# Routing nine row tiles inside the last two attention batches, computing the first patch rows directly, and reading part of a table without accumulation

### Which function is being tuned?

```python
# h: 8 batches x 164 rows x 192; the first 36 rows of a batch are image patches, the other 128 text
h = concat([einsum('bnd,ed->bne', patches(x), proj_w) + proj_b + pos, txt])
# attention, 12 heads
xn = layernorm(layernorm(h)) * ln_w
Q = xn[:, None] * W_qk[None, :, None]                      # keys are the queries
attn = softmax(causal(Q @ Q.T / sqrt(192)))
out = attn @ (xn[:, None] - mean(wte, axis=0))             # wte: 50257 x 192
h = h + (out / arange(1, 165)[:, None]) merged @ W_o.T
# switch MoE, 16 experts, at most 64 rows per expert and batch
n = rmsnorm(layernorm(h)) * ffn_ln_w
e = argmax(n @ w_router); keep = rank of the row within (batch, e) < 64
y = relu(n @ wi[e]) @ wo[e] if keep else n
h = h + layernorm(h) + max(softmax(n @ w_router)) * y
```

### What was edited?

- Row tiles are ordered 0 to 5, the first two packed text tiles, 6, 7, the third text tile. The first nine form routing stage 0, whose norms, transposes, logits and ranks are issued between the instructions of batches 6 and 7; two tiles are left for stage 1.
- The last six of the 28 table chunks are read into a buffer of the expert weights by ordinary transfers, one per batch, and reduced by VectorE in four pieces per batch; 20 accumulations instead of 26 are issued, three per batch. The table's mean is formed at the start of batch 6.
- The zero fill of the scatter buffer is issued after the last accumulations but one, not early.
- Patch rows of batches 0 and 1 come from one product each with the rows as output; the others keep the transposed way. Text rows of these two batches have a transfer of their own, and all of these have a bound on the packet length. The first weighted factors are made by ScalarE instead of VectorE.
- Warming matmuls: 17, 3 and 28 stand where 14, 16 and 56 stood; the bursts of 8, 12 and 14 around batch 0 and of 5, 8 and 5 in batches 6 and 7 are gone, and 12 stand behind the last ranks.

```diff
+ORD = [0, 1, 2, 3, 4, 5, NBATCH, NBATCH + 1, 6, 7, NBATCH + 2]
+GROUPS = [(0, 8), (8, 9), (9, 10), (10, 11)]
+STAGE = [(0, 9), (9, SLOTS)]
...
-            sp.dma_start(H[IMG:128, 0:NBATCH, :], txtA).then_inc(txt_in, 16)
+            sp.dma_start(hB[:], txtB).then_inc(hb_in, 16)
+            sp.dma_start(H[IMG:128, 0:2, :], txtA[:, 0:2, :], max_dma_last_dim=EMB * 4).then_inc(txt_in, 16)
+            sp.dma_start(H[IMG:128, 2:NBATCH, :], txtA[:, 2:NBATCH, :], max_dma_last_dim=6 * EMB).then_inc(txt2_in, 16)
...
+            sp.dma_start(mat32, cst2_d[:, C_MAT:NCST2]).then_inc(mat_in, 16)
+            plain_loads(sp)
+            for w in wte_in:
+                sp.wait_ge(w, 16 * ((WCHUNKS - WPLAIN) // WBUF - 1))
             sp.wait_ge(zero_ready, 1)
...
+                for n in range(WPLAIN):
+                    if n:
+                        sp.wait_ge(plain_used, 4 * n)
+                    sp.dma_start(plain, wv[:, WCHUNKS - WPLAIN + n, :]).then_inc(plain_in, 16)
...
             def iteration(b, i, r):
                 normalise(b, range(3, SPR))
                 for k in range(4):
-                    if more:
-                        add_wte(4 * b + 4 + k, k % 2, 2 * b + 1 + k // 2)
+                    if r is not None and k < 3:
+                        add_wte_nth(i, r + k)
...
+            def embed_rows(b):
+                for k in range(6):
+                    last = mm((bT[1], bS[1])[b][0:IMG, 0:EMB], pat_sb[:, k, b * IMG:(b + 1) * IMG], pw_sb[:, k, :], k == 0, k == 5)
+                last.then_inc(tok_ready, 1)
...
+            for h in range(HEADS):
+                last = nc.scalar.activation(AwA[:, 0, h, :], zT[:, 0, 0:SA], ACT.Copy, scale=w2[:, 0, h:h + 1])
...
+            def plain_sum(b, k):
+                dve.wait_ge(plain_in, 16 * (b + 1))
+                q = slice(k * EMB // 4, (k + 1) * EMB // 4)
+                nc.vector.tensor_reduce(psums.rearrange("p (n e) -> p n e", e=EMB)[:, ds(b, 1), q].rearrange("p n e -> p (n e)"),
+                                        plain.rearrange("p (r e) -> p e r", e=EMB)[:, q, :], X, ALU.add).then_inc(plain_used, 1)
...
+            b = NBATCH - 2
+            t_low(b, 0)
+            t_low(b, 1)
+            wo_sum(NBATCH - 3)
+            plain_total()
+            slot_total(0)
+            residual_b(0)
+            slot_total(1)
+            residual_b(1)
+            row_max(b, 3)
+            row_max(b, 4)
+            mean()
...
+            row_stats(0, 3)
+            t_low(b, 3)
+            row_factor(LAST, 0)
+            t_low(b, 4)
+            row_max(LAST, 1)
+            row_stats(3, 6)
...
+            norms(1)
+            e_copy(LAST, 2)
...
+            routed(0)
             residual(LAST)
...
+            keep(0)
+            e_copy(LAST, 3)
             norms(2)
+            place(0)
             residual_b(2)
+            row_stats(10, 11)
+            variance(3)
             norms(3)
             routed(1)
             keep(1)
             place(1)
...
-            stay_warm(bJ, 56)
+            stay_warm(bJ, 28)
```

More of the change, by code:

```diff
@@ L8 @@
 IMG = 36
+EF = 2 * IMG
 SA = 128
@@ L28 @@
 WBUF = 2
+WPLAIN = 6
 XBUF = NSLOT
@@ L293, in weights @@
                 sp.dma_start(wo_x[q], wo[ds(e, 1)].rearrange("x p c e -> (x p) c e")).then_inc(wox_in[q], 16)
-            for q in range(NSLOT):
+            for q in range(2, NSLOT):
+                weights(q, q)
+            sp.wait_ge(acc_ready, 1)
+            for q in range(2):
                 weights(q, q)
@@ L354, in rsqrt @@
                                         ALU.pow).then_inc(pow_ready, 1)
-            rsqrt(rstd[:, :, 0:2], nmr[:, :, 0:2], 1)
+            for b in range(2):
+                rsqrt(rstd[:, :, b:b + 1], nmr[:, :, b:b + 1], b + 1)
             def weigh(b, n, ks, gs=range(4)):
@@ L409, in iteration, with add_mean, ffn_rsqrt @@
                     else:
+                        if r is None:
+                            ffn_rsqrt(0)
                         normalise(b + 1, (2,))
-            with pool.Fori(0, NBATCH - 2) as b:
-                iteration(b, True)
-            iteration(NBATCH - 2, False)
-            normalise(LAST, range(3, SPR))
[L418 to L425, removed]
+            def add_mean():
+                pool.wait_ge(c_used, 1)
+                pool.wait_ge(j_used, NBATCH - 2)
+                nc.gpsimd.tensor_tensor(H[:, 0:NBATCH, :], H[:, 0:NBATCH, :], cN[:, :].unsqueeze(1).to_broadcast([128, NBATCH, EMB]),
+                                        ALU.add).then_inc(hc_ready, 1)
+            def ffn_rsqrt(g):
+                k0, k1 = GROUPS[g]
+                rsqrt(rsq[:, :, k0:k1], var[:, :, k0:k1], 4 + g)
+            with pool.Fori(0, (NBATCH - 2) // 2) as i:
+                iteration(2 * i, i, 2)
+                iteration(2 * i + 1, i, 5)
+            iteration(NBATCH - 2, 0, None)
+            normalise(LAST, range(3, SPR))
+            for g in range(1, len(GROUPS)):
+                ffn_rsqrt(g)
             def scatter(j):
-                n = 128 if j < NBATCH else BP
+                n = 128 if ORD[j] < NBATCH else BP
                 nc.gpsimd.indirect_dma_start(out=xd[:, :], out_offset=bass.IndirectOffsetOnAxis(ap=posI[0:n, j:j + 1], axis=0),
@@ L437, in _ @@
             pool.wait_ge(zero_done, 16 * (XROWS // (ZB * T)))
[L438 to L445, removed]
+            for B, (k0, k1) in enumerate(STAGE):
+                pool.wait_ge(pos_ready, B + 1)
+                pool.wait_ge(base_ready, k1)
+                for j in range(k0, k1):
+                    scatter(j)
             nb = count_blocks(pool)
@@ L516, in iteration @@
             def iteration(b, more=True):
-                if is0(b):
-                    exps(b, range(3, SPR))
                 t_copy(b, 0)
                 t_copy(b, 1)
-                if not is0(b):
-                    exps(b, range(3, SPR))
+                exps(b, range(3, SPR))
                 if more:
@@ L540, in _ @@
             zt_copy(1, 0)
+            act.wait_ge(w2_ready, 1)
+            act.wait_ge(t_used, 1)
+            for h in range(HEADS):
+                last = nc.scalar.activation(AwA[:, 0, h, :], zT[:, 0, 0:SA], ACT.Copy, scale=w2[:, 0, h:h + 1])
+                if h % 4 == 3:
+                    last.then_inc(aw0_ready, 1)
+            emb_copy(1)
             act.wait_ge(vz_ready, 9)
@@ L568, in _ @@
-            bases(0)
[L569 to L575, removed]
+                for k in range(*GROUPS[g]):
+                    nc.scalar.activation(base[:, k, :], H[:, ORD[k], :], ACT.Identity, bias=nmb[:, k:k + 1],
+                                         scale=rsq1[:, k:k + 1]).then_inc(base_ready, 1)
@@ new lines, in _ @@
+            t_copy(LAST, 0)
+            t_copy(LAST, 1)
+            exps(LAST, range(3, SPR))
+            o_copy(LAST, 0)
+            t_copy(LAST, 2)
+            o_copy(LAST, 1)
+            o_copy(LAST, 2)
+            nt_copy(1, 0, 0, bS[0])
+            nt_copy(2, 1, 0, bO[0])
+            t_copy(LAST, 3)
+            nt_copy(3, 0, 4, bS[0])
+            nt_copy(4, 1, 4, bO[0])
+            t_copy(LAST, 4)
+            nt_slot(5, 8, bS[0])
+            lx_exp(0)
+            o_copy(LAST, 3)
@@ L576, in _ @@
+            bases(0)
             bases(1)
+            nt_slot(6, 9, bS[0])
             bases(2)
[L578 to L581, removed]
+            nt_slot(7, 10, bO[1])
+            lx_exp(1)
             bases(3)
-            act.wait_ge(le_ready, 2)
-            nc.scalar.activation(lx[0:BP, NBATCH:SLOTS, :], lg[0:BP, NBATCH:SLOTS, :], ACT.Exp).then_inc(lx_ready, 1)
@@ L637, in _, with add_patches, text_stats @@
             nc.vector.memset(oneX[:], 1.0)
+            nc.vector.memset(H[BP:128, NBATCH:SLOTS, :], 0.0).then_inc(ohz_ready, 1)
             link(nc.vector.memset(mv[:, :, :, :].rearrange("p a b c -> p (a b c)"), 1.0))
-            dve.wait_ge(small_in, 16 * 4)
+            eps = 1e-5
+            def add_patches(j):
+                dve.wait_ge(tok_ready, j + 1)
+                b, m = (j, 1) if j < 2 else (2 * (j - 1), 2)
+                bank = (bT[1], bS[1], bE, bJ, bO[1])[j]
+                nc.vector.tensor_tensor(H[0:IMG, b:b + m, :],
+                                        bank[0:IMG, 0:m * EMB].rearrange("p (b e) -> p b e", b=m),
+                                        posb.unsqueeze(1).to_broadcast([IMG, m, EMB]), ALU.add).then_inc(tok_added, 1)
+                dve.wait_ge(tok_added, j + 1)
+            def text_stats(b0, b1):
+                for b in range(b0, b1):
+                    last = nc.vector.bn_stats(st6[0:SB, 1, b, :], hB[:, b, :])
+                link(last)
+                for b in range(b0, b1):
+                    last = nc.vector.bn_aggr(mv[0:SB, 1, b, :], st6[0:SB, 1, b, :])
+                link(last)
+            dve.wait_ge(pos_in, 16 * 2)
             link(nc.vector.tensor_tensor(posb, posb, pbb, ALU.add))
+            dve.wait_ge(w_in, 16 * 2)
```

(234 more changed lines are left out.)

354 lines of the change are left out of this document (140 added, 214 removed).

### What did one profiled run look like?

One profiled execution on the slowest core, in us unless ns is written; L12 is line 12 of the kernel. 1 busy time (PEld: TensorE's weight loads), 2 busy tenths in 40 slices (PEclk: granted clock), 3 DMA queues, 4 the chain that ended last, 5 costly groups with the idle time before them and its releaser, 6 DMA issues.

```text
span 400.1 us, 6851 instructions
## 1 busy us (share of the span) xinstructions
PE 351.2 (88%) x2395; PEld 315.3 (79%) x2395; DVE 198.7 (50%) x532; ACT 120.0 (30%) x411; POOL 181.4 (45%) x189
## 2 busy tenths in 40 slices
PE   7867886969989999999999999999548999999993
PEld 3456566859969989889889988889433699999992
DVE  0494793873544735537364547559774122222221
ACT  1114505234555544553534323524210011111110
POOL 3055391538567495765863612341058731111121
PEclk9998996969999999999999999999757999999998
DMA  6499999979999999999999201950023279999940
GB/s 221 173 380 274 233 258 255 233 149 184 210 197 200 209 211 211 210 213 213 212 213 213 51 2 42 280 151 2 1 79 124 71 225 283 269 269 274 280 132 17
DMA packets 20735, 74.28 MB, mean 186 GB/s; under 512 B 3180, under 2 KB 8813, under 8 KB 20202
## 3 DMA queue, kind: packets, MB, share of 16 engines
q0 software_dynamic: 8976, 38.83, 47.0%
q1 hardware_dynamic: 9034, 32.15, 27.4%
q10 hardware_dynamic: 2704, 3.04, 2.7%
HBM read 66.12 MB, written 9.25 MB: 188 GB/s over the span
## 4 chain that ended last, share of the span: by engine, by line
PE 44%; DMA 27%; issue 11%; DVE 8%; POOL 6%; ACT 2%; ACTq 1%; POOLq 1%; DVEq 0%
DMA wbuf<-in_wte 24%; PE bO L1018 15%; PE bE L1018 11%; PE bJ L1018 10%; PE bS L1018 5%; DMA hB<-in_txtB 3%; POOL AwA L364 3%; POOL wbuf L375 2%; ACT PA L496 1%; DVE AwA L753 1%; POOL PB L386 1%; PE bT L1336 1%; DVE negmax L689 1%; PE bT L1089 1%; DVE wsum L726 1%
## 5 line engine op out<-in xcount | busy, mean ns | idle before, releaser
L496 ACT ACTIVATE PA<-bS,negmax 128x128 f32<-128x128 f32 x96 | 34.0, 367 | 94.1 <-DVE negmax L689 94.1
L364 POOL TENSOR_TENSOR AwA<-zT,w 96x512 f32<-96x512 f32 x45 | 53.3, 1490 | 7.3 <-ACT zT L478 7.3
L1018 PE MATMUL bJ<-wo_sb,oTA 128*128 128x192 f32 x288 | 51.7, 328 | 0.7 <-DVE H L732 0.7
L1018 PEld LDWEIGHTS bS<-zT,AwA 96*128 96x128 f32 x384 | 48.3, 197 | 1.2
L1018 PE MATMUL bS<-zT,AwA 96*128 96x128 f32 x384 | 48.3, 281 | 0.0
L1018 PEld LDWEIGHTS bJ<-wo_sb,oTA 128*128 128x128 f32 x288 | 46.7, 191 | 1.0 <-DVE H L732 0.9
L375 POOL DMA_DIRECT2D wbuf<-in_wte x26 | 33.1, 1291 | 29.4 <-DMA wbuf<-in_wte 28.5
L1018 PE MATMUL bO<-PA,wx 96*128 96x112 f32 x384 | 45.4, 275 | 0.5 <-DVE PA L992 0.5
L1018 PEld LDWEIGHTS bO<-PA,wx 96*128 96x128 f32 x384 | 44.9, 192 | 0.7 <-DVE PA L992 0.7
L386 POOL TENSOR_TENSOR PA<-PA,rn 128x512 f32<-128x512 f32 x24 | 26.4, 1100 | 35.7 <-DVE rn L701 35.0
L434 POOL DMA_INDIRECT out<-PA,yrow x16 | 15.0, 941 | 57.8 <-DVE PA L1007 57.5
(11 more groups left out here) (243 smaller groups left out, 704.1 us busy)
## 6 DMA issues: line engine op xcount, KB each, us to landing
wbuf<-in_wte POOLq DMA_DIRECT2D x26, 1344.0 KB, 12.2
wx<-in_wi SPq DMA_DIRECT2D x16, 576.0 KB, 7.5
wx<-in_wo SPq DMA_DIRECT2D x16, 576.0 KB, 9.8
dispatched<-zeros SPq DMA_DIRECT2D x7, 675.5 KB, 26.7
wbuf<-in_wte SPq DMA_DIRECT2D x2, 1344.0 KB, 11.3
AwA<-dispatched ACTq DMA_DIRECT2D x14, 168.9 KB, 7.9
wo_sb<-in_wo_attn SPq DMA_DIRECT2D x1, 1728.0 KB, 6.6
pay<-in_cst SPq DMA_DIRECT2D x1, 1024.0 KB, 30.4
```

Of the source, the lines that this page charges most:

```text
L364: nc.gpsimd.tensor_tensor(o, zT[:, k, ss].unsqueeze(1).to_broadcast(list(o.shape)), w2[:, k, hs].unsqueeze(2).to_broadcast(list(o.shape)), ...
L496: last = nc.scalar.activation(PA[:, h, :], bank[:, j * SA:(j + 1) * SA], ACT.Exp, bias=negmax[:, h:h + 1], accum_out=lsum[:, h:h + 1])
L1018: return nc.tensor.matmul(o, l, r, start=start, stop=stop, skip_group_check=True)
```

### How long did it take before?

| what | value |
|---|---|
| median of 3 runs | 397.83 us (397.51 to 402.16) |
| profiled execution, its own time | 401.9 us |
| its span in the profile | 400.1 us |
| TensorE busy | 351.2 us, 88% |
| VectorE, GpSimd, ScalarE busy | 198.7, 181.4, 120.0 us |
| from 107.5 to 211.6 us: TensorE busy | 97.70 us of 104.1 |
| the same stretch: VectorE, GpSimd busy | 54.22, 68.86 us |
| granted TensorE clock in 40 to 70, 70 to 100, 100 to 130 us | 0.89, 0.89, 1.00 of full speed |
| granted clock in 280 to 300 us, TensorE busy there | 0.61, 9.43 us of 20 |
| chain of waits: transfers into the table buffers | 24% of the span |

### What did the forecast say?

Bounds: inputs until 39.0 us, accumulating table transfers to the seventh batch, then mostly routing behind attention. Front -5, batches 0 and 1 -8, 2 to 5 -4, batch 6 -1, batch 7 with routing -5: -23, 375 us, range 363 to 389.

### Did it help?

New time over old: 1.0102, so slower.

The changed kernel takes 402.34 us (median of 42 runs, 398.86 to 407.6); the kernel before, beside it, 401.16 us (42 runs). The ratio is 1.0102, 95% interval 1.0079 to 1.0125: about 1% slower, where 375 us was forecast. The ratio compares the faster executions of each kernel alone; over all runs the medians differ by 0.3%, and the profiled execution of the kernel before (401.9 us) is one of its slower ones, so that the two profiles differ by 1.0 us and not by 4. The profiled execution has a span of 401.1 us against 400.1.

A forecast was written before the change was run, and what follows sets the result against it.

The forecast's parts named there:

- Front and batches 0 and 1: Before batch 2: smaller first transfer and no copy and transposes shorten the front, -5 us; batches 0 and 1 shorten, -8.
- Batches 2 to 5 paced by the table transfers: Batches 2 to 5: accumulating table transfers set the pace; fewer of them give -1 us each, -4, to TensorE's own time.
- The other half of the step: Batches 2 to 5: VectorE's four extra reductions per batch fit its waits.
- Batch 6: Batch 6 was forecast to change by -1 us.
- Batch 7 and routing: Batch 7 to first expert block: 63.4 to about 58 us, -5; TensorE and VectorE gain work, two scatters follow second placement.
- Blocks: Expert blocks to the end: forecast change 0 us.
- The way to a slower end that the prediction named: About 406 us if VectorE's new work delayed row maxima and TensorE's clock fell through several batches; slower had chance 0.05.

### Why was the prediction wrong?

The prediction was 375 us from a sum of -23 us; the measured change is 1.0% slower. The largest single cause is one group of instructions in batch 6. The change brings the table's mean to the start of that batch and lets VectorE add it to the three packed text tiles while GpSimd runs its multiplications. VectorE's additions, with both operands in SBUF, took 8.2 us instead of about 1.1, TensorE waited 7.1 us for the copy queued behind them, and the batch went from 41.2 to 51.1 us. With nothing changed but the additions reading the mean from PSUM (and standing one instruction earlier), they took 1.07 us, the batch 43.0 us, and the kernel 394.95 us: 1.5% faster than before instead of 1% slower. This stall is 8.0 of the 24 us by which the two profiles miss the forecast; batches 2 to 5 make 5.4 of the rest, batch 7 with its routing 4.4, the remainder of batch 6 2.9, the blocks 2.2 and the front 1.2.

The Trainium skill, SBUF — State Buffer, section "SBUF: two separate sides", states that VectorE and GpSimd share a pair of ports as an exclusive lock: of a VectorE instruction with two SBUF inputs and a GpSimd one that reads SBUF, whichever starts first holds the pair to its end, and the other is fully blocked. The trace agrees with the blocking: 8.2 us with two SBUF inputs, 1.07 us with one, beside the same GpSimd work. It goes beyond a wait for one instruction: the longest addition took 4.2 us beside multiplications of 1.0 us.

Point by point:

- *Front and batches 0 and 1, -13 us forecast (5 from an earlier first batch, 8 from shorter batches):* right in sum, -11.8, by luck, since its parts were not: the first batch's transposes start 12.2 us earlier (39.03 to 26.86), not 5, but batch 0 then takes 43.6 instead of 36.5 us, and batch 1 25.3 instead of 31.9 us, at a granted clock of 1.00 instead of 0.89. GpSimd now issues its first accumulation between two normalisations; it waits there for the first table chunks, which land at 32.2 us, and TensorE waits 6.36 us for the normalised rows.
- *Batches 2 to 5 paced by the table transfers, -4 us forecast:* wrong, +1.4. That GpSimd waits for a transfer, and that the transfer stands in the chain of waits, did not make it the pace: with half of the transfers the four batches of the kernel before took 102.8 instead of 104.0 us, with TensorE busy 97.6 us in both. The other half of the step was right: with VectorE's new reductions cut from 1.3 to 0.24 us each, the stretch did not change (105.35 us). What adds 1.4 us stays open.
- *Batch 6, -1 us forecast:* wrong, +9.9, the failure that decided. The prediction counted VectorE's new work by durations measured without such company and did not ask what GpSimd does meanwhile. The early fold of the table, the obvious suspect with 9.6 us of VectorE, is worth only 3.0 us (the batch took 48.1 us with most of it left out): it is mostly covered by TensorE's 11.9 us of packed projections.
- *Batch 7 and routing, -5 us forecast:* mis-sized, -0.6. The prediction saw that batch 7 would get longer and took the part behind it to shrink by more. From the first transposes to the end of the last projection it grew from 19.1 to 28.8 us (TensorE's transposes and logits, its waits for VectorE, and a granted clock of 0.88 instead of 1.00); from there to the first block it shrank from 44.3 to 33.9 us. The rows of the first nine tiles (routing stage 0) are placed 39.9 us after batch 7's start, against 39.5 before (VectorE writes the positions at 292.05 and 292.14 us), so the nine scatters were not brought forward, and eleven scatters in a row, mostly 1.28 us apart, follow in both. They even start 1.7 us later, 42.4 instead of 40.6 us after batch 7's start: GpSimd's program puts its work for the last tile, which it could do only at 293.55 us, in front of the first scatter, at 294.50 us. Stage 1 has two tiles instead of three, but its chain of short dependent instructions, from the first maximum to the positions, went only from 7.5 to 6.5 us. Hiding does take place: with stage 0 put behind batch 7, the stretch grew by 8.7 us, part of it at a lower clock (0.76 instead of 0.89).
- *Blocks, 0 forecast:* +2.2. At their start the granted clock was 0.76 after and 1.00 before; the first 24 products took 3.91 instead of 2.93 us. In four variants of the changed kernel whose first block ran at full clock the blocks took 84.6 us, so most of this is the clock of the first blocks.

The way to a slower end that the prediction named, VectorE's new work delaying the row maxima and TensorE falling to the lower clock through several batches, is only half of what happened: VectorE did hold TensorE up, but by standing still, not by the amount of its work, and only in one batch. The lower clock came in batch 0 alone of the first six: 0.80 there, against 0.91 before, and 1.00 from batch 1 to batch 5.

### What carries over to other kernels?

Before work is moved to VectorE beside running GpSimd work, look at its operands: an instruction with both inputs in SBUF is to be priced by the GpSimd work beside it, and one input left in PSUM, where it comes from anyway, took that away here. A transfer that GpSimd waits for is not yet the pace; ask what TensorE itself waits for in that stretch. And a chain of short dependent instructions hardly shrinks with the number of tiles in it: here from 7.5 to 6.5 us with two tiles instead of three.

### What did the runs show of the hardware that was not expected?

GpSimd's run of seven instructions back to back let VectorE in hardly at all. One line's instructions of the changed kernel (min, median and max in ns, first and last start in us):

```profile
L910 DVE SCALAR_TENSOR_TENSOR H<-cS,cst,H x3: 634/3568/4185, 224.6 to 229.3; 128x192 f32<-128x192 f32 x3
```

The longest addition took 4.2 us, that is, over several of GpSimd's multiplications of 1.0 us each, and the last one 3.6 us, beside one GpSimd addition of 3.5 us. GpSimd's own times did not suffer: 6.14 us for six multiplications with VectorE waiting, 6.03 without.

Two inputs in SBUF are not the only case. In batch 0 of the changed kernel VectorE's multiply-and-add with constants, which has a single SBUF tensor as input, took 0.97 us instead of 0.17 and ended with one of GpSimd's multiplications, at 20.5 us. VectorE's and GpSimd's timelines:

```profile
14.69 0.17 DVE L690 TENSOR_SCALAR nwz<-nwz 128x2 f32<-128x2 f32 x1
...
19.56 0.97 DVE L690 TENSOR_SCALAR nwz<-nwz 128x2 f32<-128x2 f32 x1
```

```profile
17.47 3.03 POOL L392 TENSOR_TENSOR AwA<-zT,w 96x512 f32<-96x512 f32 x3 [2.33 <-ACT zT L521]
```

So an instruction that suddenly takes several times as long as its own form elsewhere is the sign to look for; the profile counts the standing still as busy time (VectorE was busy 40.2 us in batch 6 with the stall and 33.2 us without).
